# One gcn product with its weights standing, turned back by four transposes, and the gate ahead of the front's statistics

## The edit

The gcn product of a tile was four products of 128 rows with `axT` as the standing weights and four more with a row of ones that add the bias; its result has rows on the partitions. It becomes one product with `gcn_w` standing and 512 moving columns, its result with features on the partitions; relu adds the bias per partition and writes `gT`; four transposes put the rows back into the same bank, where the statistics and the normalization read them. On VectorE the gate of the last tile stands ahead of the front's statistics. `FILL` moves blocks in the prologue.

```diff
@@ -39,7 +39,7 @@
 AT = dict(pool_rs=3, pool_tail_rs=12, pool_dt=13, act_hn=4, act_hT=5, act_silu=9, act_bc=11,
           act_sp=12, act_exp=13, act_tail=14, dve_g=1, dve_bc=9, dve_sp=12, dve_gate=1, dve_tail=11, pe_tr=3,
           pe_z=7, pe_dbc=8, pe_dt=10, pe_turn=2, pe_out=9, act_b0=14, act_b1=2, act_b2=5, act_b3=9, act_ax=15, act_g=0, act_start=1, act_skip=2, act_y=4)
-FILL = (1, 6, 1, 0, 0, 0, 2, 10, 12)
+FILL = (1, 1, 6, 1, 0, 0, 2, 9, 12)
 CONV = (0, 0, 0, 0, 3, 3, 2, 0, 0, 0, 0, 0, 0, 0, 0, 0)
 PLAN = (2, 4, 4, 1, 1, 0, 2, 1, 2, 1, 1, 3, 3, 2, 3, 2)
 C_IN_O = (0, 2, 4, 6)
@@ -70,10 +70,9 @@
         neg_half = sb("neg_half", [P, RG])
         eps_ln = sb("eps_ln", [P, RG])
         zero = sb("zero", [P, 1])
-        ones = sb("ones", [P, P])
         neg_one = sb("neg_one", [P, RG])
         gcn_w_sb = sb("gcn_w_sb", [P, D])
-        gcn_b_sb = sb("gcn_b_sb", [P, D])
+        gcn_b_sb = sb("gcn_b_sb", [P, 1])
         bm_sb = sb("bm_sb", [P, D])
         ln_g_sb = sb("ln_g_sb", [P, 1])
         ln_b_sb = sb("ln_b_sb", [P, 1])
@@ -134,7 +133,7 @@
         w_dth = sb("w_dth", [P, DI], F32R, B)
         w_dtl = sb("w_dtl", [P, DI], F32R, B)
         axT = sb("axT", [P, TILE], F32, B)
-        g = sb("g", [P, RG, D], F32, B)
+        gT = sb("gT", [P, TILE], F32, B)
         hn = sb("hn", [P, RG, D], F32, B)
         hT = sb("hT", [P, TAPS - 1 + TILE], F32, B)
 
@@ -210,7 +209,7 @@
         adjT_multiplied = sem("adjT_multiplied")
         ax1_summed, ax1_ready = sem("ax1_summed"), sem("ax1_ready")
 
-        gcn_product, gcn_relu = sem("gcn_product"), sem("gcn_relu")
+        gcn_product, gcn_relu, g_turned = sem("gcn_product"), sem("gcn_relu"), sem("g_turned")
 
         f_stats, f_mean_var, f_var_eps, f_inv_dev = sem("f_stats"), sem("f_mean_var"), sem("f_var_eps"), sem("f_inv_dev")
 
@@ -389,7 +388,7 @@
             load(eps_sb[:, 0:1], eps1.partition_broadcast(P))
             load(eps_sb[:, 1:2], eps2.partition_broadcast(P))
             load(bm_sb[:, :], bm.partition_broadcast(P))
-            load(gcn_b_sb[:, :], gcn_b.partition_broadcast(P))
+            load(gcn_b_sb[:, :], gcn_b.rearrange("(p o) -> p o", o=1))
             load(gcn_w_sb[:, :], gcn_w)
             load(ln_g_sb[:, :], ln_g.rearrange("(p o) -> p o", o=1))
             load(ln_b_sb[:, :], ln_b.rearrange("(p o) -> p o", o=1))
@@ -417,8 +416,7 @@
             nc.gpsimd.memset(eps_ln[:, :], EPS).then_inc(consts_set, 1)
             nc.gpsimd.memset(neg_one[:, :], -1.0).then_inc(consts_set, 1)
             nc.gpsimd.memset(zero[:, :], 0.0).then_inc(consts_set, 1)
-            nc.gpsimd.memset(ones[:, :], 1.0).then_inc(consts_set, 1)
-            pool.wait_ge(consts_set, 9)
+            pool.wait_ge(consts_set, 8)
 
 
             def load_res(it, par):
@@ -579,7 +577,7 @@
             act.wait_ge(zeroed, 2)
             act.wait_ge(chunk_multiplied, TILES * CHUNKS)
 
-            act.wait_ge(consts_set, 9)
+            act.wait_ge(consts_set, 8)
             for at_ in (0, 4 * S):
                 for blk in (slice(at_, at_ + 32), slice(at_ + 32, at_ + 64)):
                     nc.scalar.activation(sel[blk, :], ident[blk, at_:at_ + 32], ACT.Copy).then_inc(selectors_ready, 1)
@@ -592,15 +590,14 @@
 
             def front_relu(a):
                 act.wait_ge(gcn_product, a + 1)
-                wait(act, f_normed, RG * a)
-                nc.scalar.activation(g[:, :, :], M0g, ACT.Relu).then_inc(gcn_relu, 1)
+                nc.scalar.activation(gT[:, :], M0[:, :], ACT.Relu, bias=gcn_b_sb[:, :]).then_inc(gcn_relu, 1)
 
             def front_hn(a):
 
                 act.wait_ge(f_mean_scaled, a + 1)
                 wait(act, h_turned, a)
                 for q in range(RG):
-                    nc.scalar.activation(hn[:, q, :], g[:, q, :], ACT.Identity, bias=nb[:, q:q + 1],
+                    nc.scalar.activation(hn[:, q, :], M0g[:, q, :], ACT.Identity, bias=nb[:, q:q + 1],
                                          scale=rs[:, q:q + 1]).then_inc(f_normed, 1)
 
             def front_hT(a):
@@ -848,9 +845,9 @@
             dve.wait_ge(zeroed, 2)
 
             def front_g(a):
-                dve.wait_ge(gcn_relu, a + 1)
+                dve.wait_ge(g_turned, a + 1)
                 for q in range(RG):
-                    last = nc.vector.bn_stats(stats[:, q, :], g[:, q, :])
+                    last = nc.vector.bn_stats(stats[:, q, :], M0g[:, q, :])
                 last.then_inc(f_stats, 1)
                 dve.wait_ge(f_stats, a + 1)
                 nc.vector.tensor_copy(stat_in[:, :], stats[:, 0, 0:1])
@@ -922,6 +919,8 @@
                         nc.vector.tensor_tensor(pr[k % NPR][:, :, :], hs[k % NHS][:, :, 1:],
                                                 spread_bank("C", k)[:, :].unsqueeze(1).to_broadcast([P, H, TILE]), ALU.mult)\
                             .then_inc(C_multiplied, 1)
+                    if tail and n == AT['dve_gate']:
+                        tail_gate(b - 1, 1 - par)
                     if front:
                         if n == AT['dve_g']:
                             front_g(b + 1)
@@ -930,8 +929,6 @@
                         if n == AT['dve_sp']:
                             front_spd(b + 1, 1 - par)
                     if tail:
-                        if n == AT['dve_gate']:
-                            tail_gate(b - 1, 1 - par)
                         if n == AT['dve_tail']:
                             tail_stats(b - 1, 1 - par)
 
@@ -1074,10 +1071,13 @@
             def front_gcn(a):
                 pe.wait_ge(ax1_ready, a + 1)
                 wait(pe, sp_abs_relu, 4 * a)
+                mm(M0[:, :], gcn_w_sb[:, :], axT[:, :], start=True, stop=True).then_inc(gcn_product, 1)
+
+            def front_gtr(a):
+                pe.wait_ge(gcn_relu, a + 1)
                 for q in range(RG):
-                    mm(M0g[:, q, :], axT[:, P * q:P * q + P], gcn_w_sb[:, :], start=True, stop=False)
-                    last = mm(M0g[:, q, :], ones[0:1, :], gcn_b_sb[0:1, :], start=False, stop=True)
-                last.then_inc(gcn_product, 1)
+                    last = nc.tensor.transpose(M0g[:, q, :], gT[:, P * q:P * q + P], ident[:, :])
+                last.then_inc(g_turned, 1)
 
             def front_tr(a):
                 pe.wait_ge(f_normed, RG * (a + 1))
@@ -1091,7 +1091,6 @@
                     h, k = j // TAPS, j % TAPS
                     if j == 0:
                         pe.wait_ge(h_ready, a + 1)
-                        pe.wait_ge(gcn_relu, a + 1)
                     last = mm((M0, M1)[h][:, :], w_cv_sb[:, h, k, :], hT[:, k:k + TILE], start=(k == 0), stop=(k == TAPS - 1))
                     if k == TAPS - 1:
                         last.then_inc(conv_summed, 1)
@@ -1191,6 +1190,8 @@
                             sum_state(b - 1, k)
                     if front and not tail and n == 0:
                         front_gcn(b + 1)
+                    if front and n == (0 if tail else 1):
+                        front_gtr(b + 1)
                     if n == AT['pe_tr']:
                         if adj_:
                             adj_blocks(b + 2, sum(PLAN[:n]), sum(PLAN[:n + 1]))
@@ -1232,8 +1233,10 @@
             fill(0)
             front_gcn(0)
             fill(1)
+            front_gtr(0)
+            fill(2)
             front_tr(0)
-            fill(2)
+            fill(3)
             front_xc(0, 0, TAPS)
             front_xc(0, TAPS, H * TAPS)
             front_z(0, 0)
```

## The computation

```python
x = layernorm(x + gnn0(x, x2, adj, adj, ...))      # stage A
# stage B (scan stage)
h = relu(adj @ x @ gcn_w + gcn_b)
mu = h.mean(-1); var = h.var(-1)
h = (h - mu) * rsqrt(var + EPS) * ln_g + ln_b
xc, z = split(h @ w_in)                            # 256 channels each
u = silu(causal_conv4(xc) + conv_b)
dt, B, C = split(u @ w_xp); dt = softplus(dt @ w_dt + b_dt)
# scan over the rows, 256 channels x 16 states
state = exp(dt * A) * state + dt * B * u
y = (sum over states of state * C + u * D_skip) * silu(z)
out = layernorm(x + y @ w_out)
```

## Where the time went without the edit

| what | value |
|---|---|
| time, median of 3 (lowest to highest) | 1178.39 us (1174.11 to 1179.45) |
| profiled execution, its time / its span | 1176.16 us / 1174.6 us |
| busy share PE / DVE / ACT / POOL | 87% / 90% / 44% / 28% |
| DVE busy of the 77 us from 702 to 779 | 75.37 us |
| PE busy in the same stretch | 70.64 us |
| mean granted TensorE clock | 0.935 |

### Profiler output for the unedited kernel

How to read it: one execution, slowest core, us unless ns; L and a number is a source line. 1 busy time by engine, 2 the same in 40 slices (tenths; PEclk the granted TensorE clock), 3 DMA queues, 4 the chain that set the end, 5 groups by cost and what they waited for, 6 DMA issues and landing times. The chain is left out here.

```text
span 1174.6 us, 13465 instructions
## 1 busy us (share of the span) xinstructions
PE 1017.3 (87%) x4242; PEld 703.8 (60%) x4242; DVE 1058.9 (90%) x864; ACT 515.5 (44%) x914; POOL 325.1 (28%) x208
## 2 busy tenths in 40 slices
PE   2789999989999999999988989989889798785665
PEld 1567776767777777444555646656556455553454
DVE  5899999999999998713999999999989999999995
ACT  3344333333334242224555555736456456455431
POOL 5100101000000101001245273463632734537330
PEclk9899999999999999999998999989999899795666
DMA  9999999999999999847444253254442532101000
GB/s 259 247 189 326 318 317 330 317 335 303 348 302 350 308 335 271 174 160 257 148 150 165 91 193 139 84 190 149 145 155 80 196 143 73 36 20 53 20 26 9
DMA packets 190907, 226.43 MB, mean 193 GB/s; under 512 B 8608, under 2 KB 164320, under 8 KB 176528
## 3 DMA queue, kind: packets, MB, share of 16 engines
q1 hardware_dynamic: 107008, 165.69, 44.3%
q10 hardware_dynamic: 80768, 52.70, 18.3%
q0 software_dynamic: 3088, 7.54, 2.3%
HBM read 162.72 MB, written 63.18 MB: 192 GB/s over the span
## 5 line engine op out<-in xcount | busy, mean ns | idle before, releaser
L774 DVE STREAM_TRANSPOSE at<-rows 128x1024 f32<-128x1024 f32 x136 | 267.0, 2003 | 27.1 <-DMA rows<-in_adj 14.9
L979 PE MATMUL yT<-ah,xh 128*128 128x512 f32 x512 | 214.1, 418 | 54.5 <-DVE al L782 54.5
L486 POOL TENSOR_TENSOR dBuP<-dtu,b_sb 128x1024 f32<-128x1024 f32 x64 | 166.0, 2594 | 271.0 <-DVE hs L915 208.0
L527 ACT ACTIVATE ah<-at 128x2048 fp32r<-128x2048 f32 x64 | 122.5, 1913 | 241.0 <-PE yT L979 229.9
L1066 PE MATMUL bank<-adjc,xm 128*128 128x512 f32 x448 | 216.8, 614 | 0.8 <-ACT axT L591 0.8
L979 PE MATMUL yT<-al,xh 128*128 128x512 f32 x512 | 201.4, 393 | 0.0
L979 PE MATMUL yT<-ah,xl 128*128 128x512 f32 x512 | 201.3, 393 | 0.0
L1148 PE MATMUL yT<-ident,pr 128*128 128x128 f32 x1024 | 160.8, 312 | 24.0 <-DVE pr L922 24.0
L915 DVE TENSOR_TENSOR_SCAN hs<-dA,zero,dBuP 128x1026 f32<-128x1026 f32 x64 | 166.9, 2609 | 8.3 <-ACT dA L681 8.3
L681 ACT ACTIVATE dA<-dt,A_sb 128x512 f32<-128x512 f32 x256 | 169.4, 712 | 9.2 <-POOL dt L467 6.4
L1148 PEld LDWEIGHTS yT<-ident,pr 128*128 128x128 f32 x1024 | 142.3, 163 | 49.7 <-DVE pr L922 33.8
(11 more groups left out here) (148 smaller groups left out, 1049.0 us busy)
## 6 DMA issues: line engine op xcount, KB each, us to landing
adjT<-at SPq DMA_DIRECT2D x56, 1024.0 KB, 7.8
adjc<-adjT SPq DMA_DIRECT2D x56, 1024.0 KB, 4.9
rows<-in_adj SPq DMA_DIRECT2D x152, 256.0 KB, 8.9
rows<-in_adj ACTq DMA_DIRECT2D x136, 256.0 KB, 9.1
b_sb<-b_dram ACTq DMA_DIRECT2D x32, 512.0 KB, 3.8
xm<-in_x SPq DMA_DIRECT2D x4, 512.0 KB, 15.7
xs<-in_L_gnn_x SPq DMA_DIRECT2D x4, 512.0 KB, 14.9
res<-in_x POOLq DMA_DIRECT2D x8, 256.0 KB, 7.6
```

The source lines that it names most:

```text
L486: nc.gpsimd.tensor_tensor(dBu(n, par)[:, :, 1:], dtu[par][:, :, :], b_sb[pair % 2][:, nB(n) % 2:nB(n) % 2 + 1, :].to_broadcast([P, H, TILE ...
L527: nc.scalar.activation(ah[c % 2][:, :], at[c % 2][:, :, :].rearrange("p m t -> p (m t)"), ACT.Copy)\
L774: last = nc.vector.transpose(dst.rearrange("p m (g i) -> p g m i", i=32), src.rearrange("p g (i m) -> p g m i", i=32))
L979: last = mm(acc[k][:, :], w[:, b, :], v[c % 2][:, cols], start=(b == 0 and j == 0), stop=(b == KB - 1 and j == 2))
```

## Expected

VectorE was taken to set the time in the scan stage. 6 us from the negated mean plus 3.6 us at the start, less 0.5 us at window heads, made about 9 us, to 1169.3 us, range 1164.5 to 1175.5.

## Timing with the edit

Run time went down by 0.56%.

| what | before | after |
|---|---|---|
| time, median of 6 runs each | 1179.28 us | 1172.12 us |
| lowest to highest | 1174.11 to 1182.87 us | 1171.42 to 1173.84 us |
| ratio after / before | | 0.9944, 95% interval 0.9928 to 0.9961 |
| profiled execution, its time / its span | 1176.16 / 1174.6 us | 1173.02 / 1171.5 us |
| mean granted TensorE clock | 0.935 | 0.938 |

The change gives 7.2 us in the medians and 3.1 us between the two profiled executions; the one of before was among its quicker ones. What follows is read from that pair, so it accounts for 3.1 us.

A forecast was written before the change was run, and what follows sets the result against it.

The forecast's parts named there:

- the start: Prologue and first window: shorter gcn chain 1.3 us, one adjacency block fewer 0.9 us, spread-bank wait gone 1.4 us; together 3.6 us.
- The hold-up of the negated mean: VectorE's front statistics: with the gate ahead, the instruction starts after GpSimd's product, giving back 1.0 us in six windows, 6 us.
- TensorE at the windows' heads: Each window's head: four more transposes ahead of the spread banks, VectorE there a microsecond sooner; 0.5 us lost in all.
- The strongest way to the other side: Window heads: transposes delay spread banks 0.66 us, gate waits 1 us more, in seven windows; about 1186 us; slower 0.05.

## Looking back

### Why the prediction held, and which of its steps failed

Forecast were 1169.3 us, between 1164.5 and 1175.5, and faster by over 0.5% with a chance of 0.74. Measured were 1172.12 us, a ratio of 0.9944 (0.9928 to 0.9961). Direction and range held. Two terms of the sum were mis-sized, the start too small and TensorE's late banks far too small, and that the time still fell inside the range owes something to luck: the two errors partly cancel.

**The hold-up of the negated mean, 1.0 us in six windows: right.** The reasoning was that this four-element instruction ended with GpSimd's product of dBu, whatever its own length, and that the gate of 1.2 us in front of it would let GpSimd finish first. It fell from 7.6 to 1.4 us over the kernel. With the gate moved ahead alone, nothing else changed, it fell to the same 1.4 us. It also happens the other way round: GpSimd's own four-element product right behind (nb) took 0.20 us before; after the change it comes 0.1 us behind the start of a scan of VectorE's and took 2.24 us, to the scan's end. The timeline of after, window 3:

```profile
785.46 2.35 DVE L912 TENSOR_TENSOR_SCAN hs<-dA,zero,dBuP 128x1026 f32<-128x1026 f32 x1
785.56 2.24 POOL L455 TENSOR_TENSOR nb<-mr,rs 128x4 f32<-128x4 f32 x1
```

The Trainium skill, page "SBUF — State Buffer", section "Who interferes with whom", says of the port pair that VectorE and GpSimd share that, where the two contend for it, whoever issues first has it for the whole instruction while the other blocks; by that, the trace agrees in both directions, as each of the two instructions ended with the longer one that had begun before it. No wait of VectorE's follows from the second hold-up in the traces.

**The start, 3.6 us: too small.** The forecast took 1.3 us from the shorter chain around the gcn product, 0.9 us from an adjacency block moved away and 1.4 us from a wait for a spread bank. The chain gave 1.46 us (3.96 to 2.50 us from the product to the statistics). By the first step after scan 0 of window 1 the lead was 5.8 us, once the 0.3 us that was there beforehand is taken off. The forecast laid the 1.4 us wait to the bank's place behind the products; the traces lay it to the clock. Behind the eight products of 128 columns TensorE's granted clock fell to 0.76 from 556 to 563, and four adjacency products took 3.29 us where they take 1.88 us. Behind the one product of 512 columns it stayed at 1.00. Four more waits for C banks later in window 0, 1.45 us together, weren't foreseen either and were gone too. With the product, its transposes and the moved prologue blocks alone, the gate left behind the statistics, the kernel took 1173.69 us, against 1178.86 us for the kernel before.

**TensorE at the windows' heads, "I take 0.5 us off in all": wrong, and the step that failed.** VectorE's waits for the banks of C in windows 1 to 5 rose from 0.9 to 8.3 us. The prediction named the four transposes and VectorE's earlier arrival and set 0.5 us on the two together; it had no term for the granted clock. Two causes add up here. The first is VectorE's earlier arrival, which is worth far more than was set on it: with the gate moved alone the waits in these windows were 4.6 us, with TensorE's stand and clock at the heads as before. The second comes with the new product: with it alone they were 4.0 us.

The second works through the clock. At each head TensorE has stood for VectorE, and its first 3 to 4 us behind the stand run at a granted 0.50 to 0.56, which is the level of 1.2 GHz for all or most of them. The first 7 us of window 2 run at 0.56 of full speed, where it was 0.77 before. In window 5 it is 0.57 and 0.78, in window 4 0.63 and 0.78, and window 3 went the other way, 0.77 and 0.62. With the new product in place, the gate moved or not, the stand ahead of window 2 is 4.5 us where it was 2.0 us. All that stands between the restart and the second C bank, the sums of the last two states, the new transposes and the adjacency blocks above all, took 15.33 us where it took 13.27 us, and VectorE waits at the end of it. The transposes themselves cost 0.44 us of this at the full clock and 0.86 us at half.

That the late banks are what gave the gain back is shown twice. With the gcn product issued four times over, which only fills TensorE's stand with 512-column products, the clock at the heads of windows 1, 2, 3 and 5 is 1.00, the waits are 0.0 us and the time is 1165.75 us, although TensorE has 2.6 us more to do in each of six windows. With two adjacency blocks moved from step 2 of the window to step 12, the clock at the head of window 2 stays at 0.56, the waits are 1.2 us over the kernel and the time is 1166.79 us. The slow restart alone therefore costs little; it costs because the queue behind it is full.

**The strongest way to the other side, 0.66 us at each head for the transposes and 1 us for the gate: its first half happened, its second didn't.** The gate, now first, waited for nothing in any window but the last, where it had waited before (2.64 us before, 2.52 us after). The transposes, the slow head and VectorE's earlier arrival together cost up to 2.18 us a window, more than the 0.66 us named for the transposes. It stayed faster because the start and the hold-up together gave 12 us.

**The main cause of the measured outcome** is a gain at the start, 5.8 us in the profiled pair, from the shorter chain around the gcn product and from a granted clock that no longer falls behind it. The gain of 6.2 us on the negated mean is taken back whole by TensorE's late C banks, and some of the start's with it. From the first step after scan 0 of window 1 to the same place of window 6 the negated mean took 5.2 us less and the waits for the banks of C 7.3 us more, and VectorE's lead fell from 6.06 to 3.57 us. With the product, its transposes and the moved prologue blocks alone the kernel took 1173.69 us, a ratio of 0.9954 (0.9937 to 0.9971) to the kernel before, most of the change's 0.9944. With the gate moved alone it took 1177.05 us, a ratio of 0.9975 (0.9961 to 0.9989): there too 3.6 of the 6.2 us came back as waits for the banks of C, with a stand of TensorE of 2.01 us.

What stays open in part: the two profiled executions differ by 3.1 us and the medians by 7.2 us, with an interval of the ratio that allows 4.6 to 8.5 us. Runs of the kernel before scatter from 1174.11 to 1182.87 us, and its profile was of 1176.16 us. Two things speak for a profile of before that was lucky. The profile of the kernel with the gate moved alone, whose start is the same, came to window 1 3.09 us later, with a granted clock of 0.53 against 0.76 in the 7 us behind the gcn product. And VectorE stood 4.87 us for the last projection in the profile of before and 6.39 to 7.99 us in all five others, where TensorE ran it in part at half clock. How often either happens in the executions that weren't profiled is not known. Nor were the product, its transposes and the moved prologue blocks timed one by one, so their shares of the gain at the start stay open.

### What to carry to other kernels

When two engines are both over nine tenths busy in a stage, time taken out of one can be given back as waits for the other unless the other's queue at that place is shortened too, as 3.6 of 6.2 us were here: look for the bank or buffer that it will reach sooner, and for what stands ahead of its writer. A stand of TensorE at a loop's edge is priced with the granted clock behind it (0.50 for some 4 us here) and not only with its own length; filling it with wide products, or moving work out of the stretch behind it, was worth 6.4 and 5.3 us here, nearly as much as the change itself. A tiny instruction whose duration varied from 170 to 1252 ns was being held: see whose instruction it ends with, and put a long one that isn't held in front of it.

### What the runs showed of the hardware

- The length of a stand did not settle the granted clock. In the kernel before, eight gcn products of 128 columns and one spread ran ahead of the stand, which lasted 2.00 us ahead of window 2 and 1.98 us ahead of window 3; 4 us from 704 on the granted clock averaged 0.62, and from 780.5 on 0.50. With four gcn products of 512 columns and the same spread ahead, and stands of 1.92 and 1.82 us, it was 1.00 in both; ahead of window 4 of that kernel, with the same work and a stand of 1.87 us, it was at half from 848 on, 2 us behind the restart. The Trainium skill, page "TensorE: Matmul & The Clock Gate", section "What's actually happening", has it that the array's default state is throttled and that activity releases the throttle; by that, the trace agrees at windows 2 and 3, but not with the fall told next, for which TensorE had been busy.
- The clock also fell with TensorE busy throughout. Behind eight gcn products of 128 columns in the first window it was 0.76 (kernel before) and 0.53 (gate moved alone) from 556 to 563, with TensorE busy 7.00 of 7.00 us and 0.69 us of idle time ahead of the products; four adjacency products took 3.29 and 3.78 us where they take 1.88 us. In the four kernels with products of 512 columns in that place it was 1.00.
- A four-element product of GpSimd (128x4) took 0.20 us alone and 2.2 us at the median when a scan of VectorE's with its inputs in SBUF ran at the same time; it ended with the scan.
